# A graph layer's dense sums in float32r: one product of 512 columns in place of three, and 16 gathered blocks in place of 19

## The chip, the cores and the metric

The kernel runs on one core of a Trainium2 chip. A core has TensorE (PE in the profile, its weight loads PEld), VectorE (DVE), ScalarE (ACT), GpSimd (POOL) and SyncE (SP), each with its own instruction stream, and they meet at semaphores. The metric is the device time of one execution in microseconds; before the change it is 1061.81 us, the median of 1061.67, 1061.81 and 1062.4.

## What is computed

```python
out_deg = maximum(segment_sum(ones, src), 1);  in_cnt = segment_sum(ones, dst)
t1  = x @ W1
msg = (t1[src] + (x[src] * x[dst]) @ W2) / (sqrt(out_deg[src]) * sqrt(out_deg[dst]))
agg = segment_sum(msg, dst)
e   = where(in_cnt > 0, t1 + agg, 0) + b
e   = leaky_relu(e, 0.01);  e = e / max(norm(e), 1e-12)
out = layernorm(x + e)
```

There are 6250 nodes of 256 float32 features and 200000 edges, sorted by `dst`. Since both matrix products are linear, the kernel sums rows first. With rs = 1/sqrt(out_deg) and y = rs * x, it forms s = rs[d] * (sum of y[src] over the edges into node d) and then the block's output from u = x + s, v = x * s and u @ W1 + v @ W2.

## The kernel before

The nodes are 49 blocks of 128. The program has two stages with a change of block between them (a third, for general inputs, is skipped by a flag).

The first stage counts out-degrees: 98 histogram groups of 2048 edges, for each of which a one-hot of the low seven bits and one of the high bits are multiplied on TensorE. VectorE makes the high one-hots (L357) and, for 58 groups, the low ones (L366); for the others the low factor is a sign step made by ScalarE alone (L480) or by GpSimd and ScalarE (L298, L474). In between, VectorE makes the gather tables (L374 to L389) and the list keys (L399 to L406): for the dense blocks, 15 sets of 128 edge lists are fetched by GpSimd with indirect DMAs (L282), one per set. Each list holds the edges of two destination nodes; its keys say for every edge the source's low bits and, in one number, the destination and the source block. TensorE turns the keys, ScalarE copies them to `tab` (L487). At the end VectorE takes the degrees (L418), ScalarE the square root (L500), VectorE refines 1/sqrt into `rs` (L425).

Then y is split into three bfloat16 parts, in eight chunks of 7, 7, 7, 7, 7, 7, 4 and 3 blocks: the high part by ScalarE (L506) or VectorE (L439), the remainder by VectorE (L447), the middle part by ScalarE (L512), the low part by VectorE (L433). The parts stay in SBUF (`yp`) and each chunk is stored to `y_parts` in HBM by SyncE (L257).

The second stage has two kinds of destination blocks. For a dense block, 16 windows of 8 nodes make a matrix of edge counts, source by destination: VectorE makes one-hots of the list keys (L998: `key_hot`, then `lo_hot`, for four windows at a time, two buffers), TensorE multiplies them (L858, four matmuls a window), ScalarE copies the counts out of PSUM as float16 (L772). The next 16 slots multiply the counts with y: for each of the 49 source blocks one matmul for each of the three parts (L877), 256 columns, 257 for the last part, whose extra column of ones gives the in-degree. For the other 19 blocks, GpSimd gathers the edges' rows from `y_parts`, 128 rows of 1536 bytes per indirect DMA (L739), eight of these tiles to a group, 77 groups, in a ring of four groups; TensorE multiplies a group's rows with a one-hot of 48 destinations (48 matmuls, L840, and one for the in-degrees, L846) and VectorE adds the result to `gT` at a moving base (L976, L978).

The order of the second stage is written out as slots u = 0, 1, ...: every engine runs through the slots in its own loop, and within a slot the order of its calls is the order of its queue. TensorE does in a slot a group if one is due, a window, a sixteenth of the previous dense block's product, and steps of block ends that are due. Group g stands at slot 17 + 6g. A block end is a chain of calls spread over the slots behind the last of its sums: VectorE's u and v (L1022, L1025) after 4 slots, TensorE's transposes (L904) after 5, ScalarE's copy (L790) after 6, the weights (L916, float32, eight matmul instructions) after 7, then the activation, norm, residual and layer norm on VectorE and ScalarE after 10, 13 and 16. GpSimd's queue in this stage holds only the gathers, SyncE's only the loads of x and the stores.

```python
for s in range(SPLIT[i], SPLIT[i + 1]):
    for m in range(PARTS) if s > 0 else reversed(range(PARTS)):
        n = D + 1 if m == PARTS - 1 else D
        last = nc.tensor.matmul(g_ps[:, c % 2, 0:n], counts[:, c % 2, s, :],
                                yp_1[:, s, m * D:m * D + n], ...)
```

Of the kernel before, what the change touches and what calls it, by code (L numbers as in the profile page):

```python
# [5 lines left out]
F32 = mybir.dt.float32  # L24
BF16 = mybir.dt.bfloat16
I32 = mybir.dt.int32
U16 = mybir.dt.uint16
# [19 lines left out]
PARTS = 3  # L47
X_CHUNKS = ((0, 7), (7, 14), (14, 21), (21, 28), (28, 35), (35, 42), (42, 46), (46, 49))
HT = 16
# [6 lines left out]
HIGH_ON_ACT = (1, 2, 3, 5, 6)  # L56
# [3 lines left out]
LAST_SOONER = 3  # L60
SPAN = 7
# [4 lines left out]
def build(nc, x, src, dst, w1, w2, bias, src_t, dst_t, starts, spans, out):  # L66
# [14 lines left out]
    WQ = WB // QUARTERS  # L81
    QT = WQ * WT
    SETS = -(-BD * WB * LISTS_W // P)
# [3 lines left out]
    TAB = SETS * P  # L87
    assert TAB >= BD * WB * WT and LKEYS % 2 == 0 and LKEYS <= P
# [10 lines left out]
    with ctx:  # L99
# [26 lines left out]

        yp_1 = sb("yp_1", [P, BLOCKS, PARTS * D + 2], BF16)
        yp = yp_1[:, :, 0:PARTS * D].rearrange("p b (k d) -> p b k d", k=PARTS)
# [12 lines left out]
        s_hi = sem("s_hi"); s_r1 = sem("s_r1"); s_mid = sem("s_mid"); s_lo3 = sem("s_lo3")  # L141
        s_hi_act = sem("s_hi_act"); s_rs = sem("s_rs")
# [3 lines left out]
        s_ystore = sem("s_ystore")  # L146
# [3 lines left out]
        with ph1:  # L150
            def sb1(name, shape, dt):
                return ph1.enter_context(nc.sbuf_tensor(name, shape, dt))

            src_i = sb1("src_i", [P, TT], I32)
            dst_f = sb1("dst_f", [P, GT], F32)
            starts_i = sb1("starts_i", [P, ROW_CHUNKS], I32)

            lo2 = sb1("lo2", [P, TT, 2], BF16)
            hi2 = sb1("hi2", [P, TT, 2], BF16)
            half_lo = sb1("half_lo", [P, TT], F32)  # L160
            iota_b = sb1("iota_b", [P, P], BF16)
            iota_h = sb1("iota_h", [P, P], F16)
            ones = sb1("ones", [1, P], F32)

            lo_hot1 = sb1("lo_hot1", [P, 2, HT, P], BF16)
            lo_hotp = sb1("lo_hotp", [P, G_RING, HT, P], BF16)
            iota_half = sb1("iota_half", [P, P], BF16)
            hi_hot1 = sb1("hi_hot1", [P, HI_RING, HT, HI_COLS], BF16)
            step_sums = sb1("step_sums", [P, BLOCKS], F32)
            zeros_b = sb1("zeros_b", [P, P], BF16)  # L170
            xs = sb1("xs", [P, BLOCKS, D], F32)
            deg = sb1("deg", [P, BLOCKS], F32)
            rtmp = sb1("rtmp", [P, BLOCKS], F32)
            thr_i = sb1("thr_i", [P, SETS], I32)
# [4 lines left out]
            start_h = sb1("start_h", [P, P], F16)  # L179
            ones_w = sb1("ones_w", [P, P], BF16)  # L180
            widx = sb1("widx", [P, SETS], I32)


            words = yp_1[:, :, :].rearrange("p b e -> p (b e)").bitcast(I32)
            WWORDS = 2 * SETS * P
            wedge = words[:, 0:WWORDS].rearrange("p (s k e) -> p k s e", k=2, s=SETS)
            wbits, wkey = (words[:, i * WWORDS:(i + 1) * WWORDS].rearrange("p (k s e) -> p k s e", k=2, s=SETS)
                           for i in (1, 2))
            wkey = wkey.bitcast(F32)
            bits = words[:, WWORDS:WWORDS + 2 * TT].rearrange("p (k t) -> p k t", k=2)  # L190

            free = words[:, 3 * WWORDS:]

            ends_at = [BLOCKS * (PARTS * D + 2) // 2]

            def from_end(n):
                ends_at[0] -= n
                return words[:, ends_at[0]:ends_at[0] + n]

            lo_step = from_end(HT * P).bitcast(BF16).rearrange("p (k t n) -> p k t n", k=2, t=HT)  # L200
            differ = from_end(P).bitcast(F32)
            iota_i = from_end(P)
            start_i = from_end(P)
            in_reach = from_end(P)[0:1, 0:GROUPS].bitcast(F32)
            assert GROUPS <= P
            assert 3 * WWORDS <= ends_at[0] and 2 * TT <= 2 * WWORDS

            starts_below = free[:, 0:ROW_CHUNKS * P // 2].bitcast(BF16).rearrange("p (c w) -> p c w", w=P)
            found = free[:, ROW_CHUNKS * P // 2:]
            SW = (ROW_CHUNKS * SETS + 1) // 2  # L210
            row_i = found[:, 0:ROW_CHUNKS]
            row_bits = found[:, ROW_CHUNKS:3 * ROW_CHUNKS].rearrange("p (k c) -> p k c", k=2)
            row_h = found[:, 3 * ROW_CHUNKS:4 * ROW_CHUNKS].bitcast(F16).rearrange("p (k c) -> p k c", k=2)
            in_set, before_set = (found[:, at:at + SW].bitcast(BF16)[:, 0:ROW_CHUNKS * SETS]
                                  .rearrange("p (c s) -> p c s", s=SETS)
                                  for at in (4 * ROW_CHUNKS, 4 * ROW_CHUNKS + SW))
            assert 3 * WWORDS + ROW_CHUNKS * P // 2 + 4 * ROW_CHUNKS + 2 * SW <= ends_at[0]
# [8 lines left out]
            step_ps = ps1("step_ps", [P, 512])  # L226
            wt_ps = ps1("wt_ps", [P, 2, 512])
# [8 lines left out]
            list_batches = [(k, s, min(4, SETS - s)) for s in range(0, SETS, 4) for k in range(2)]  # L236
            turn_at = {KEYS_AT + 1 + TURN_STEP * b: b for b in range(len(list_batches))}
            kept_by = {b: next(i for i in range(2, len(stepped)) if stepped[i - 2] >= g) for g, b in turn_at.items()}

            with nc.Block() as block:  # L240
                @block.sync
                def _(sp):
# [12 lines left out]
                    for c, (b0, b1) in enumerate(X_CHUNKS):  # L255
                        sp.wait_ge(s_lo3, c + 1)
                        sp.dma_start(y_dram[b0 * P:b1 * P, :].rearrange("(c p) d -> p c d", p=P),  # L257
                                     yp_1[:, b0:b1, 0:PARTS * D]).then_inc(s_ystore, 16)
# [3 lines left out]
                def _(pool):  # L262
                    nc.gpsimd.iota(start_i[:, :], pattern=[[LIST_N, P]], base=0, channel_multiplier=0)
                    nc.gpsimd.iota(iota_i[:, :], pattern=[[1, P]], base=0, channel_multiplier=0)
                    nc.gpsimd.iota(thr_i[:, :], pattern=[[SET_N, SETS]], base=ND0, channel_multiplier=LIST_N)
# [8 lines left out]
                    nc.gpsimd.memset(ones_b[:, :], 1.0)  # L274
                    nc.gpsimd.memset(differ[:, :], 0.0)
# [28 lines left out]

                @block.vector
                def _(dve):
# [12 lines left out]
                    link(nc.vector.tensor_scalar(row_i[:, :], starts_i[:, :], float(-ND0), None, ALU.add))  # L319
                    nc.vector.tensor_single_scalar(row_bits[:, 0, :], row_i[:, :], SET_N.bit_length() - 1,  # L320
                                                   ALU.arith_shift_right)
                    link(nc.vector.tensor_single_scalar(row_bits[:, 1, :], row_i[:, :], SET_N - 1, ALU.bitwise_and))
# [68 lines left out]
                    def list_keys():  # L391
# [3 lines left out]
                        dve.wait_ge(s_half, 1)  # L395

                        turned = "p s e -> p e s"
                        edge, of_src = wedge.rearrange("p k s e -> p k e s"), wbits.rearrange("p k s e -> p k e s")
# [37 lines left out]
                    for c, (b0, b1) in enumerate(X_CHUNKS):  # L436
# [14 lines left out]
                        if c >= 1:  # L451
                            low_part(c - 1)
# [123 lines left out]
        with ph2:  # L576
# [135 lines left out]
            with nc.Block() as block:  # L712
# [18 lines left out]
                def _(pool):  # L731
# [20 lines left out]
                    for g in range(GROUPS):  # L752
                        gathers(g)
# [665 lines left out]
```

## Time and profile before

| | |
|---|---|
| time, median of three | 1061.81 us |
| span of the profiled execution, first to last instruction | 1060.4 us |
| TensorE busy | 899.2 us, 85%, 12472 matmuls |
| its weight loads | 796.4 us, 75% |
| VectorE busy | 746.1 us, 70% |
| GpSimd busy | 695.1 us, 66% |
| ScalarE busy | 480.4 us, 45% |
| chain that ended last, by engine | PE 66%, ACT 10%, DVE 9%, POOL 7%, issue 4% |
| DMA | 155.76 MB, mean 147 GB/s |

Busy time is an average over stages. The first stage, to about 160 us, is carried by VectorE and ScalarE; the split of y follows to about 199 us; the second stage takes the rest. Matmuls are pipelined, so the busy time of a group of them is more than what they add to the time; how far they stand apart is seen in the chain and the timeline. The span leaves 1.4 us to the median of the timed runs.

### The profile page before, as it was taken

Reading aid. Unit: us, or ns where it says so; the run is one execution under the profiler, and the core shown is the slowest. Engines: PE = TensorE matmul, PEld = TensorE weight load, DVE = VectorE, ACT = ScalarE, POOL = GpSimd, SP = SyncE. Lnnn points to the kernel's source line nnn. Section 1 sums busy time; section 2 is a strip of 40 time slices with the busy share of each in tenths; the row PEclk is TensorE's granted clock in tenths of the full one; section 3 lists DMA queues with packets and bytes.
Section 4 is the critical chain, followed back from the end, with each engine's and each line's share of the span. In section 5 each row is a group of like instructions: output and inputs, shape, how many; then the busy total and the mean of one; then the engine's idle time right before and its main releaser. Section 6 shows DMA issues by size and latency. Waiting matters only on the chain.

```text
span 1060.4 us, 30386 instructions
## 1 busy us (share of the span) xinstructions
PE 899.2 (85%) x12472; PEld 796.4 (75%) x12472; DVE 746.1 (70%) x1740; ACT 480.4 (45%) x1221; POOL 695.1 (66%) x678
## 2 busy tenths in 40 slices
PE   3346660299999999999999999999999999999993
PEld 2245550178888888898898888888888888888882
DVE  8998989845567667667675675675776766766742
ACT  5689997423334334334343343343433433433421
POOL 3738960377777777777777777777777777777000
PEclk9995555579999999999999999999999999999997
DMA  9200004755656666665666665666655665656100
GB/s 315 72 1 2 2 1 156 248 159 160 170 168 178 169 178 172 174 178 170 178 179 169 177 178 167 177 176 168 176 173 169 178 180 169 178 168 168 31 22 20
DMA packets 68115, 155.76 MB, mean 147 GB/s; under 512 B 12006, under 2 KB 37668, under 8 KB 67972
## 3 DMA queue, kind: packets, MB, share of 16 engines
q0 software_dynamic: 40144, 123.12, 41.0%
q1 hardware_dynamic: 27828, 30.65, 8.9%
q8 instruction: 100, 1.64, 0.6%
q14 instruction: 43, 0.35, 0.1%
HBM read 137.69 MB, written 16.03 MB: 145 GB/s over the span
## 4 chain that ended last, share of the span: by engine, by line
PE 66%; ACT 10%; DVE 9%; POOL 7%; issue 4%; DMA 1%; DVEq 1%; POOLq 0%; SPq 0%
PE g_ps L877 39%; PE grp_ps L840 8%; PE win_ps L858 8%; PE emb_ps L916 8%; POOL y_rows L739 7%; ACT yp L480 5%; ACT lo_hotp L474 4%; DVE xs L447 2%; PE uvT_ps L904 2%; DVE yp L433 1%; PE grp_ps L846 1%; DVE lo_hot L366 1%; DVE yp L329 1%; DVE hi_hot L357 1%; PE grp_ps L893 1%
## 5 line engine op out<-in xcount | busy, mean ns | idle before, releaser
L739 POOL DMA_INDIRECT y_rows<-y_parts,idx_tab x616 | 586.2, 952 | 191.3 <-issue 182.2
L877 PE MATMUL g_ps<-yp,counts 128*128 128x256 bf16 (+1 forms) x4410 | 567.8, 273 | 0.0
L877 PEld LDWEIGHTS g_ps<-yp,counts 128*128 128x128 f16 x4410 | 406.9, 98 | 48.2
L772 ACT CAST counts<-win_ps 128x392 f16<-128x392 f32 x480 | 231.2, 485 | 442.3 <-PE win_ps L858 439.1
L998 DVE TENSOR_TENSOR key_hot<-iota_w,pairs 128x1568 f16<-128x1568 f16 x120 | 116.7, 973 | 185.2 <-PE win_ps L858 183.6
L858 PE MATMUL win_ps<-key_hot,lo_hot 128*128 128x98 f16 x1920 | 167.6, 210 | 47.8 <-DVE lo_hot L998 46.8
L858 PEld LDWEIGHTS win_ps<-key_hot,lo_hot 128*128 128x128 f16 x1920 | 129.8, 99 | 67.9 <-DVE lo_hot L998 47.8
L998 DVE TENSOR_TENSOR lo_hot<-iota_w,pairs 128x2048 f16<-128x2048 f16 x120 | 146.9, 1224 | 44.7 <-PE win_ps L858 44.7
L840 PEld LDWEIGHTS grp_ps<-hot,y_rows 128*128 128x128 bf16 x3696 | 103.5, 96 | 18.0 <-issue 8.9
L840 PE MATMUL grp_ps<-hot,y_rows 128*128 128x48 bf16 x3696 | 106.4, 183 | 10.7 <-DMA y_rows<-y_parts,idx_tab 5.8
L298 POOL TENSOR_TENSOR lo_hotp<-iota_half,lo 128x2048 bf16<-128x2048 bf16 x24 | 87.8, 3688 | 26.4 <-PE step_ps L545 26.2
L916 PE MATMUL emb_ps<-w_sb,uvT 128*128 128x256 f32 x392 | 94.2, 384 | 1.6 <-ACT uvT L790 1.6
L545 PE MATMUL hist_ps<-hi_hot,lo_hot 128*128 128x50 bf16 x928 | 45.0, 212 | 41.2 <-DVE lo_hot L366 41.1
L916 PEld LDWEIGHTS emb_ps<-w_sb,uvT 128*128 128x128 f32 x392 | 71.8, 193 | 10.3 <-ACT uvT L790 1.7
L480 ACT ACTIVATE yp<-iota_b,half_lo 128x128 bf16<-128x128 bf16 x256 | 76.0, 394 | 0.0
L366 DVE TENSOR_TENSOR lo_hot<-iota_w,lo 128x2048 bf16<-128x2048 bf16 x58 | 70.5, 1216 | 6.4 <-PE hist_ps L545 6.4
L545 PEld LDWEIGHTS hist_ps<-hi_hot,lo_hot 128*128 128x128 bf16 x928 | 38.7, 114 | 46.2 <-DVE lo_hot L366 45.7
L357 DVE TENSOR_TENSOR hi_hot<-iota_w,hi 128x800 bf16<-128x800 bf16 x98 | 52.2, 565 | 0.0
L474 ACT ACTIVATE lo_hotp<-lo_hotp 128x2048 bf16<-128x2048 bf16 x24 | 44.6, 1908 | 0.0
L796 ACT ACTIVATE ysum<-emb 128x256 f32<-128x256 f32 x49 | 20.5, 418 | 37.3 <-DVE emb L1052 37.3
L744 POOL MEMSET yp<- 128x98 bf16 x1 | 0.2, 187 | 49.6 <-POOLq L240 49.6
L790 ACT COPY uvT<-uvT_ps 128x512 f32<-128x512 f32 x49 | 28.9, 590 | 4.2 <-PE uvT_ps L904 4.2
(136 smaller groups left out, 738.6 us busy)
## 6 DMA issues: line engine op xcount, KB each, us to landing
y_rows<-y_parts,idx_tab POOLq DMA_INDIRECT x616
y_parts<-yp SPq DMA_DIRECT2D x6, 1344.0 KB, 5.1
xs<-in_x_dram SPq DMA_DIRECT2D x1, 6144.0 KB
xb<-in_x_dram SPq DMA_DIRECT2D x48, 128.0 KB
out_dram<-o_sb SPq DMA_DIRECT2D x48, 128.0 KB
src_i<-in_src_t_dram SPq DMA_DIRECT2D x1, 784.0 KB, 4.5
y_parts<-yp SPq DMA_DIRECT2D x1, 768.0 KB, 4.4
y_parts<-yp SPq DMA_DIRECT2D x1, 576.0 KB, 5.6
```

What stands on the lines that cost most here:

```text
L298: nc.gpsimd.tensor_tensor(lo_hotp[:, i % G_RING, :, :].rearrange("p t (c two) -> p t c two", two=2), iota_half[:, :].rearrange("p (c two) ...
L366: last = nc.vector.tensor_tensor(lo_hot1[:, i % 2, :, :].rearrange("p t (c two) -> p t c two", two=2), iota_bps[:, :].rearrange("p (c two) ...
L474: last = nc.scalar.activation(low, low, ACT.Sign)
L480: last = nc.scalar.activation(lo_step[:, k % 2, t, :], iota_b[:, :], ACT.Sign, bias=half_lo[:, g * HT + t:g * HT + t + 1])
L545: last = nc.tensor.matmul(into[:, 0:HI_COLS], low[:, t, :], hi_hot1[:, g % HI_RING, t, :], start=False, stop=False)
L739: nc.gpsimd.indirect_dma_start(out=y_rows[:, g % RING, t, :], out_offset=None, in_=y_dram[:, :], in_offset=bass.IndirectOffsetOnAxis(ap=id ...
L772: nc.scalar.copy(counts[:, c % 2, :, i * WN:(i + 1) * WN], win_ps[:, i % 2, 0:KEYS].rearrange("p (d s) -> p s d", s=BLOCKS)).then_inc(s_cn ...
L840: nc.tensor.matmul(grp_ps[:, at + h * W:at + (h + 1) * W], y_rows[:, g % RING, t, of:of + P], hot[:, g % 2, t, :], start=(t == 0 and m == ...
L858: last = nc.tensor.matmul(win_ps[:, i % 2, t * LKEYS:(t + 1) * LKEYS], lo_hot[:, (i // WQ) % 2, of, :], key_hot[:, (i // WQ) % 2, of, :], ...
L877: last = nc.tensor.matmul(g_ps[:, c % 2, 0:n], counts[:, c % 2, s, :], yp_1[:, s, m * D:m * D + n], start=(s == 0 and m == PARTS - 1), sto ...
L916: last = nc.tensor.matmul(emb_ps[:, 0:D], uvT[:, i * H + h, :], w[:, h, :], start=(i == 0 and h == 0), stop=(i == 1 and h == H - 1))
L998: last = nc.vector.tensor_tensor(hots[:, Q % 2, :, :].rearrange("p t (c two) -> p t c two", two=2), iota_ps[:, 0:cols].rearrange("p (c two ...
```

## The change

y gets two forms. In SBUF stay two parts of 12 bits in float32r (`yp`, 512 columns a source block); the counts are float32r too, and a source block costs one matmul of 512 columns. Its two halves of 256 are summed at the block's end: ScalarE scales the low half (`low_sums`), VectorE adds the high half, u and v. For the gathers the three bfloat16 parts go through a staging buffer of three chunks to HBM. The split is done anew: VectorE or GpSimd scales x, ScalarE takes the first, middle and high parts, VectorE the remainder and the last part, GpSimd the low half. In-degrees no longer come from the sums: the lists of all 49 blocks are fetched (25 sets), and before the split VectorE makes masks from their keys (`list_masks`, three passes over the 3200 keys a partition of 8 and of 17 sets; `edges_met`, four operations over 520 columns), 49 small matmuls sum them, and the flag is set there. Blocks gathered are 16, dense ones 33; a group (65 of them) stands at slot 17 + 7.9 g. The ring of gathered rows is seven units of two tiles, and each unit is given back by itself. One-hots of keys are made for two windows at a time in three buffers. The program asks for a descriptor area of 4096 bytes.

```diff
-RING = 4
+UNIT = 2
+RING = 7
-NEAR = 4
+NEAR = 3
-GATHER_BLOCKS = 19
+GATHER_BLOCKS = 16
-SLOTS_A_GROUP = (60, 10)
+SLOTS_A_GROUP = (79, 10)
+STAGE = 3
+Y_ON_POOL = (2, 4, 6)
+HOT_WINDOWS = 2
+HOT_RING = 3
+PAIR_RING = 4
-    SETS = -(-BD * WB * LISTS_W // P)
+    SETS = -(-BLOCKS * LISTS_B // P)
+        yp = sb("yp", [P, BLOCKS, HALVES * D], F32R)
...
@@ GpSimd, first stage @@
+                    pool.wait_ge(s_rs, 1)
+                    for c in Y_ON_POOL:
+                        b0, b1 = X_CHUNKS[c]
+                        for b in range(b0, b1):
+                            last = nc.gpsimd.tensor_scalar(xs[:, b, :], xs[:, b, :], rs[:, b:b + 1], None, ALU.mult)
+                        last.then_inc(s_yp, 1)
+                    for c, (b0, b1) in enumerate(X_CHUNKS):
+                        pool.wait_ge(s_high, c + 1)
+                        nc.gpsimd.tensor_tensor(yp[:, b0:b1, D:HALVES * D], xs[:, b0:b1, :],
+                                                yp[:, b0:b1, 0:D].bitcast(F32), ALU.subtract).then_inc(s_low, 1)
...
@@ VectorE, first stage @@
+                    def list_masks():
+                        dve.wait_ge(s_wtc, len(list_batches))
+                        for at, keys, step in ((slice(0, GSETS * P), tab_g[:, :], 1.0),
+                                               (slice(GSETS * P, SETS * P), tab[:, 0, :], float(BLOCKS))):
+                            nc.vector.tensor_single_scalar(masks[:, at, 1], keys, step, ALU.is_ge).then_inc(s_mask, 1)
...
+                    def edges_met():
+                        dve.wait_ge(s_masks, 1)
+                        link(nc.vector.tensor_single_scalar(mine[:, :], dst_f[:, 0:GROUPS * TILES], float(ND0), ALU.is_lt))
...
+                    list_masks()
+                    edges_met()
                     dve.wait_ge(s_histall, 1)
...
+                    def remainder(c):
+                        b0, b1 = X_CHUNKS[c]
+                        dve.wait_ge(s_p0, c + 1)
+                        if c >= 2:
+                            dve.wait_ge(s_p2, c - 1)
+                        nc.vector.tensor_tensor(rest[:, c % 2, 0:b1 - b0, :], xs[:, b0:b1, :],
+                                                stage[:, c % STAGE, 0:b1 - b0, 0:D], ALU.subtract).then_inc(s_r, 1)
...
+                    scaled(0)
+                    for c in range(CHUNKS):
+                        if c + 1 < CHUNKS and c + 1 not in Y_ON_POOL:
+                            scaled(c + 1)
+                        remainder(c)
+                        if c >= 1:
+                            last_part(c - 1)
+                        if c == 4:
+                            in_degrees()
+                    last_part(CHUNKS - 1)
+                    flag()
...
@@ ScalarE, first stage @@
+                    def first_part(c):
...
+                        if c >= STAGE:
+                            act.wait_ge(s_ystore[c % STAGE], c // STAGE * 16)
+                        nc.scalar.copy(stage[:, c % STAGE, 0:b1 - b0, 0:D], xs[:, b0:b1, :]).then_inc(s_p0, 1)
...
+                    first_part(0)
+                    for c in range(CHUNKS):
+                        if c + 1 < CHUNKS:
+                            first_part(c + 1)
+                        middle_part(c)
+                        if c >= 1:
+                            high_half(c - 1)
+                    high_half(CHUNKS - 1)
...
@@ second stage @@
-            counts = sb2("counts", [P, 2, BLOCKS, P], F16)
+            counts = sb2("counts", [P, 2, BLOCKS, P], F32R)
...
-                            for m in range(PARTS) if s > 0 else reversed(range(PARTS)):
-                                n = D + 1 if m == PARTS - 1 else D
-                                last = nc.tensor.matmul(g_ps[:, c % 2, 0:n], counts[:, c % 2, s, :],
-                                                        yp_1[:, s, m * D:m * D + n],
-                                                        start=(s == 0 and m == PARTS - 1),
-                                                        stop=(s == BLOCKS - 1 and m == PARTS - 1))
+                            last = nc.tensor.matmul(g_ps[:, c % 2, :], counts[:, c % 2, s, :], yp[:, s, :],
+                                                    start=(s == 0), stop=(s == BLOCKS - 1))
...
+                        for q in range(UNITS):
+                            k = g * UNITS + q
+                            pe.wait_ge(s_rows[k % RING], (k // RING + 1) * (16 * UNIT))
...
+                            nc.vector.scalar_tensor_tensor(out=uv[:, 1, :], in0=g_ps[:, b % 2, 0:D],
+                                                           scalar=rs[:, at:at + 1], in1=low_sum[:, :],
+                                                           op0=ALU.mult, op1=ALU.add).then_inc(s_whole, 1)
+                            dve.wait_ge(s_whole, b + 1)
+                            nc.vector.tensor_tensor(uv[:, 0, :], uv[:, 1, :], xb[:, e, :], ALU.add)
+                            nc.vector.tensor_tensor(uv[:, 1, :], uv[:, 1, :], xb[:, e, :], ALU.mult).then_inc(s_uv, 1)
...
-    nc = _bacc.Bacc("TRN2", target_bir_lowering=False, num_devices=1)
+    nc = _bacc.Bacc("TRN2", target_bir_lowering=False, num_devices=1, dynamic_dma_scratch_size=4096)
```

## Rows read from the trace of the kernel before

**Rows 1.** The chain of waits, 300 to 326 us: start, duration, what
```profile
304.49 3.02 DMA y_rows<-y_parts,idx_tab
...
310.34 1.73 PE emb_ps L916 x8
...
319.47 0.18 PE win_ps L858 x4
319.66 0.99 PE g_ps L877 x9
320.65 0.44 PE uvT_ps L904 x4
321.09 1.21 PE grp_ps L840 x48
```

**Rows 2.** Busy time by stretch: length, PE, PEld, DVE, ACT, POOL, clock, DMA
```profile
56.00:160.00 104.00, 62.72 (x1345) 56.40 (x1345) 94.27 (x131) 99.11 (x208) 75.14 (x21) 0.65 0.01 2
...
600.00:700.00 100.00, 97.95 (x1320) 86.94 (x1319) 67.58 (x182) 37.85 (x105) 75.84 (x80) 1.00 0.61 175
```

**Rows 3.** The gathers' line, L739: duration ns, first and last start, waits
```profile
L739 POOL DMA_INDIRECT y_rows<-y_parts,idx_tab x616: 942/946/1206, 205.5 to 979.9; - x154
...
  issue: 182.2, 598
  PE grp_ps L846: 7.0, 17
```

**Rows 4.** Groups of instructions by line, second stage: busy us, mean ns, idle before
```profile
L877 PEld LDWEIGHTS g_ps<-yp,counts 128*128 128x128 f16 x4410 | 406.9, 98 | 48.2
L772 ACT CAST counts<-win_ps 128x392 f16<-128x392 f32 x480 | 231.2, 485 | 442.3 <-PE win_ps L858 439.1 <-issue 1.9
...
L998 DVE TENSOR_TENSOR lo_hot<-iota_w,pairs 128x2048 f16<-128x2048 f16 x120 | 146.9, 1224 | 44.7 <-PE win_ps L858 44.7
...
L998 DVE TENSOR_TENSOR key_hot<-iota_w,pairs 128x1568 f16<-128x1568 f16 x120 | 116.7, 973 | 185.2 <-PE win_ps L858 183.6 <-ACT pairs L761 1.1
...
L916 PE MATMUL emb_ps<-w_sb,uvT 128*128 128x256 f32 x392 | 94.2, 384 | 1.6 <-ACT uvT L790 1.6
...
L916 PEld LDWEIGHTS emb_ps<-w_sb,uvT 128*128 128x128 f32 x392 | 71.8, 193 | 10.3 <-ACT uvT L790 1.7
```

**Rows 5.** The timeline of the first stage, GpSimd and VectorE, around the list fetches
```profile
15.96 1.11 POOL L282 DMA_INDIRECT yp<-in_spans_dram,widx  x1 [12.88 <-DVE widx L347]
...
33.77 0.95 POOL L282 DMA_INDIRECT yp<-in_spans_dram,widx  x1 [0.30 <-issue]
...
68.57 3.61 POOL L298 TENSOR_TENSOR lo_hotp<-iota_half,lo 128x2048 bf16<-128x2048 bf16 x1 [19.66 <-PE step_ps L545]
...
41.52 4.02 DVE L399 TENSOR_SCALAR yp<-yp 128x1920 int32<-128x1920 int32 x1
...
57.79 0.57 DVE L357 TENSOR_TENSOR hi_hot<-iota_w,hi 128x800 bf16<-128x800 bf16 x1
```

**Rows 6.** Groups of instructions by line, first stage: busy us, mean ns, idle before
```profile
L298 POOL TENSOR_TENSOR lo_hotp<-iota_half,lo 128x2048 bf16<-128x2048 bf16 x24 | 87.8, 3688 | 26.4 <-PE step_ps L545 26.2
...
L433 DVE TENSOR_TENSOR yp<-xs,yp 128x1792 bf16<-128x1792 f32 x6 | 12.1, 2020 | 0.0
L512 ACT CAST yp<-xs 128x1792 bf16<-128x1792 f32 x6 | 10.1, 1680 | 7.3 <-DVE xs L447 7.3
```

**Rows 7.** The timeline from the degrees to the first gather
```profile
158.85 0.21 DVE L418 TENSOR_SCALAR deg<-hist_ps 128x49 f32<-128x49 f32 x1 [4.89 <-PE hist_ps L571]
...
161.15 1.93 DVE L439 TENSOR_SCALAR yp<-xs,rs 128x256 bf16<-128x256 f32 x7
...
205.47 0.97 POOL L739 DMA_INDIRECT y_rows<-y_parts,idx_tab  x1 [2.24 <-DMA y_parts<-yp]
```

**Rows 8.** The chain of waits at the end of the split
```profile
199.12 5.57 DMA y_parts<-yp
```

**Rows 9.** The timeline of the last products
```profile
1034.70 2.50 PE L877 MATMUL g_ps<-yp,counts 128*128 128x256 bf16 x21
```

More of the change, by code:

```diff
@@ L24 @@
 F32 = mybir.dt.float32
+F32R = mybir.dt.float32r
 BF16 = mybir.dt.bfloat16
 I32 = mybir.dt.int32
-U16 = mybir.dt.uint16
 F16 = mybir.dt.float16
@@ L173, in build @@
             rtmp = sb1("rtmp", [P, BLOCKS], F32)
+            degrees = sb1("degrees", [P, BLOCKS], F32)
+            met_sum = sb1("met_sum", [P, 1], F32)
+            in_sums = sb1("in_sums", [P, 2], F32)
+            in_edges = sb1("in_edges", [P, 1], F32)
+            ones_f = sb1("ones_f", [P, 1], F32)
+            ones = sb1("ones", [1, P], F32)
             thr_i = sb1("thr_i", [P, SETS], I32)
@@ L203, in build @@
[L203 to L212, printed above, removed]
@@ new lines, in build @@
+            zeros_b = sbh("zeros_b", [P, P], BF16)
+            differ = sbh("differ", [P, P], F32)
+            step_sums = sbh("step_sums", [P, BLOCKS], F32)
+            lo_hot1 = sbh("lo_hot1", [P, 2, HT, P], BF16)
+            lo_hotp = sbh("lo_hotp", [P, G_RING, HT, P], BF16)
+            lo_step = sbh("lo_step", [P, 2, HT, P], BF16)
+            hi_hot1 = sbh("hi_hot1", [P, HI_RING, HT, HI_COLS], BF16)
+            hist.close()
+            BX = max(b1 - b0 for b0, b1 in X_CHUNKS)
+            stage = sb1("stage", [P, STAGE, BX, PARTS * D], BF16)
@@ L220, in ps1 @@
+            rest = sb1("rest", [P, 2, BX, D], F32)
             def ps1(name, shape):
@@ L572, in _ @@
                                      start=False, stop=True).then_inc(s_histall, 1)
+                    pe.wait_ge(s_masks, 1)
+                    for b in range(BLOCKS):
+                        last = nc.tensor.matmul(in_ps[:, b:b + 1],
+                                                masks[:, b * LISTS_B:(b + 1) * LISTS_B, :].rearrange("p l i -> p (l i)"),
+                                                ones_b[:, :], start=True, stop=True)
+                    last.then_inc(s_indeg, 1)
+                    pe.wait_ge(s_insum, 1)
+                    nc.tensor.matmul(in_ps[0:1, P:P + 1], in_edges[:, :], ones_f[:, :],
+                                     start=True, stop=True).then_inc(s_inall, 1)
         ph2 = ExitStack()
@@ L768, in keep_counts @@
                         act.wait_ge(s_win, u + 1)
+                        if i == 0 and c == 1:
+                            for slot in range(STAGE):
+                                act.wait_ge(s_ystore[slot], 16 * len(range(slot, CHUNKS, STAGE)))
                         if i == 0 and c >= 2:
@@ L804, in row_std @@
                         nc.scalar.activation(std[:, e:e + 1], veps[:, e:e + 1], ACT.Sqrt).then_inc(s_std, 1)
-                    pair_up(0)
-                    pair_up(1)
+                    for Q in range(PAIR_RING):
+                        pair_up(Q)
                     for u in range(ALL):
@@ L815, in _ @@
                                 block_sums(ends[n][2])
+                        for n in ends_due(u, 1):
+                            if ends[n][1] == DENSE:
+                                low_sums(n)
                         for n in ends_due(u, 6):
```

450 lines of the change are left out of this document (219 added, 231 removed).

## The prediction

> **What bounds the kernel now.** I read the chain of waits first, then the stretch table, then the gathers' own line. From about 305 us on the chain is TensorE without a gap: windows of four matmuls in 0.18 us, dense products at 0.99 us for nine (0.111 each), a gathered group's 48 in 1.21, four transposes in 0.44, the weights of a block end in 1.73. Just ahead of that stretch it is GpSimd, whose last tile lands 3.02 us after its issue [rows 1]. The stretch table has TensorE busy 98 of 100 us in the middle of the stage, GpSimd 76, VectorE 68, at clock 1.00 [rows 2]. GpSimd's 76 looks like slack and is none: 598 of its 616 gathers waited for nothing but 0.30 us of issue, only 7 us in all for TensorE, and 616 of them run from 205.5 to 979.9 [rows 3], so (979.9-205.5)/615 = 1.259 us each. Two engines stand at their limit together: eight gathers take 10.07 us, and six slots of TensorE do too. A change that helps one gains only until the other ends it.
>
> **TensorE.** A dense block's source now costs one matmul of 512 columns instead of three of 256: 33 x 49 = 1617 instead of 4410. The trace has no float32r. Nearest rows: a float32 matmul of 256 columns is two instructions, eight in 1.73 us, so 0.216 each [rows 1, 4]. A product of 512 columns read in one pass streams as long as two bf16 ones of 256, 0.22 us. Bounds: 0.21 below; above 0.216 + 0.110 = 0.33 if its weight load (the four float32 transposes of 128 columns take 0.110 us each [rows 1]) stands in front of it instead of beside it; 4 x 0.108 = 0.43 if a float32r column costs half of what a float32 one does (0.432 us for 256). I take 0.216: the float32 loads of the weights matmuls, 193 ns against 98 for f16 [rows 4], lie wholly beside their matmuls, as eight in 1.73 us leave no gap.
>
> A group of gathers now comes every 7.9 slots. TensorE in it: windows 7.9 x 0.18 = 1.42; products 7.9 x 49/16 x 0.216 = 5.23; the group 1.21; block ends 7.9 x 49/544 x (1.73 + 0.44) = 1.54; sum 9.40. The same sum for now (6 x 0.18 + 6 x 147/16 x 0.111 + 1.21 + 0.11 + 6 x 49/496 x 2.17) is 9.80 where 10.07 were used, 2.7% unaccounted; with that, 9.65. GpSimd keeps 10.07. So GpSimd becomes the bound and TensorE waits about 0.4 us a group for rows.
>
> **Gathers.** 16 blocks make 65 groups, 520 tiles: 520 x 1.259 = 654.8 us where 774.4 were, -120. The ring falls from 32 tiles to 14, 17.5 us of lead; with the last tile of a group landing 4 us after its start this holds while TensorE is early. For places where it is late after a block end I allow 4 us (bounds 0 and 25).
>
> **VectorE and ScalarE in the stage.** The one-hots come for two windows at a time. Their durations fit 0.153 us + 0.52 ns a column (973 and 1224 ns [rows 4]), so 0.56 + 0.69 = 1.25 for two windows, 0.63 a slot instead of 0.55. A dense end gets one more operation (about 0.4 us, 33 times), a group loses three sums and one addition. VectorE now works 0.676 x 1.68 = 1.14 us a slot; after, about 1.05 to 1.15 of 1.27. It is covered, closely: queued behind its waits are the next one-hots, for which TensorE waits. ScalarE has 0.49 us of counts a slot [rows 4] and gains 33 small copies; covered.
>
> **First stage.** ScalarE is its bound from 56 to 160 us (99 of 104 us, VectorE 94) [rows 2]. Three edits lie on this path. (1) 25 list fetches instead of 15 on GpSimd's queue: (33.77-15.96)/14 = 1.27 each [rows 5], so the last starts at 15.96 + 1.1 + 24 x 1.27 = 47.5 (1.1 for the sets' one-hots ahead, twice 490 elements more at 1.13 ns, the rate of [rows 6]) and lands near 51.5; VectorE comes for them at 42.6. The list keys took 41.5 to 57.8, 16.3 us for 15 sets, in turned order; for 25 sets straight through I take 12 (bounds 10 and 27), end 63.5, +5.7. ScalarE waits only for the third of the five operations, which I put at +4; four more list tables to copy, 0.5 each by the rate of its casts [rows 6], add 2: +6 in all (bounds 0 and 15). GpSimd's low factors start 12.7 us later; after the first three it idles 19.7 us now [rows 5], so nothing. (2) Masks and reached edges on VectorE behind its last one-hot: three passes over 3200 elements and four operations over 520 at 1.13 ns an element (2.02 us for 1792 [rows 6]), 10.8 + 2.4 = 13.2, of which 4.9 us are the idle time ahead of the degrees [rows 7]: +8 (bounds 3 and 13). So 1/sqrt is ready at 161.15 + 14 = 175.
>
> (3) The split. Now 44.3 us from there to the first gather (161.15 to 205.47 [rows 7]). After, VectorE scales 31 blocks (1.93 us for 7) and subtracts twice over 12544 elements (2.02 for 1792): 8.6 + 28.3 = 37; ScalarE copies three times (1.68 for 1792 [rows 6]): 35; GpSimd scales 18 blocks and subtracts once, at 1.80 ns an element (3688 ns for 2048) 8 + 22.6 = 31, but each chunk only behind ScalarE's high half. A staging buffer of three chunks adds a wait: the first part of chunk c+3 waits for the store of chunk c (5.6 us, [rows 8]), behind it on ScalarE wait the middle parts and high halves. Walked through in these orders from 0: chunk 0 is scaled at 1.9, its first part ready at 3.7, remainder 5.8, middle part 7.5, last part 9.7 (behind chunk 1's remainder), stored at 15.3; so chunk 3's first part ends at 17.0, its remainder at 18.8, its last part at 26.6, its store at 32, and chunk 6's first part at 33; the last part of chunk 7 ends at 43, the last high half at 44 and GpSimd's subtractions, each behind its high half, at 49; then the change of block, the smaller memset and the first issue, about 4. First gather 53 us after 1/sqrt (bounds 44 and 65), at 228: +23 with (1) and (2).
>
> The Trainium skill (GPSIMD Engine Reference, Elementwise — side-by-side cycle accounting) gives 4497 ns for GpSimd's float32 addition of 2048 elements, and its Key points say that GpSimd shares its SBUF interfaces with VectorE and contends with operations of two inputs there; no row here shows a float32 one, the 16-bit one took 3688 beside a VectorE that worked 94 of 104 us. By the page's figure the subtractions cost 27.6 instead of 22.6 us, as an estimate, and the split ends 2 us later.
>
> **Tail.** Now 80.5 us lie behind the last gather. After: landing 4, the rest of the group 0.3, 18 slots to the last product 18 x 0.66 + 0.4 = 12.3, two or three block ends 5.4, then as now from the last product (1034.70 + 21 x 0.111 = 1037.0 [rows 9]) to 1060.4, 23.4, plus 0.8 for the low sums: 46. -34.
>
> **Sum.** -120 + 4 + 23 - 34 = -127 on a span of 1060.4: 933; the runs' median lies 1.4 above the span, 935.
>
> **Rivals.**
> - A: a second bound close by. VectorE's 1.15 of 1.27 us a slot, with its waits, or TensorE at 0.25 a product, makes a slot 1.33 instead of 1.27: 544 x 0.06 = +33, 968; a setup at its upper bounds adds 20. For: VectorE's place in front of the windows. Against: it works 68 of 100 us now and TensorE's chain shows no wait for it.
> - B: other side. The float32r weight load stands ahead of each product: 0.326. Group 1.027 x (4.17 + 24.2 x 0.326) = 12.4 us; 65 groups 806 instead of 655, and the 18 slots 6 more: 935 + 157 = 1092, slower by 30. It decides the sign from 0.31 a product on. For: float32 loads take twice the f16 ones. Against: the eight weights matmuls hide theirs.
> - C: float32r at half of float32: 0.43. Group 15.0, 975 + 12: 1267. For: nothing shown reads float32 in one pass at full rate, except perhaps the transposes (0.110 us for 128 columns, which is also what two passes would take).
> - D: the products hold, but less comes of it because gathers slow down: the program now asks for a smaller area for the queue's descriptors (4096). If a gather took 1.4 us, 520 x 0.14 = +73: 1008. For: nothing in the trace; 14 tiles in flight are under half of what the ring now allows.
>
> The Trainium skill (TensorE: Matmul & The Clock Gate, Weight-path perf modes) says that the fast weight load is off for float32 inputs. By that rule the load grows, which is rival B's premise; the trace agrees with the longer load (193 against 98 ns) and does not show that it is exposed.
>
> **Chances.** Forecast 0.68, its own range 912 to 955; A 0.16; B 0.07; C 0.04; D 0.04; the rest below 912 (a setup at its lower bounds). A measurement of this kernel tells 0.2%, 2 us, from no change. Faster 0.88, the same 0.01, slower 0.11 (B and C). The range reaches down to 908 and up through A to 990.
>
> **What would show it.** Right: eight gathers still in 10.0 us and none waiting; TensorE's products 0.216 apart with short waits for rows; first gather near 228; last product near 907. Wrong: GpSimd waiting for TensorE (then the products or VectorE bind), products 0.3 apart, a first gather beyond 245, windows waiting for one-hots.

## The result, and the profile after

The changed kernel takes 997.5 us (median of four runs, 997.25 to 997.75) where the kernel before takes 1061.8: ratio 0.939, 95% interval 0.938 to 0.941. It is faster by 64 us; forecast were 935 us, and the time lies just above the range of 908 to 990. The profiled execution has a span of 995.5 us. Against the prediction's points it divides so:

| | predicted | measured | difference |
|---|---|---|---|
| 1/sqrt ready | 175 | 179.0 | +4 |
| from there to the first gather (split) | 53 | 73.5 | +20.5 |
| first to last gather | 659 | 687.8 | +29 |
| last gather to the end | 46 | 55.2 | +9 |

The chain of waits in the middle of the second stage (start, duration, what; the last three rows are from the tail: the last gathered group, then products that follow each other without windows) answers to [rows 1]:

```profile
607.41 1.21 PE grp_ps L933 x48
608.62 0.18 PE win_ps L950 x4
608.80 0.77 PE g_ps L963 x3
609.57 0.20 PE win_ps L950 x4
609.77 0.98 PE g_ps L963 x4
...
950.91 1.21 PE grp_ps L933 x48
...
956.00 4.19 PE g_ps L963 x18
...
960.62 1.40 PE g_ps L963 x6
```

TensorE is still the chain. A bare slot (one window and its products, without a group or a block end) is 0.18 + 0.77 = 0.95 to 0.97 us, where 0.18 + 3 x 0.216 = 0.83 were reckoned. The gathers' line beside [rows 3], then two stretches beside [rows 2]:

```profile
L819 POOL DMA_INDIRECT y_rows<-y_parts,idx_tab x520: 940/946/1206, 252.5 to 940.3; - x174
...
  issue: 138.7, 453
  PE grp_ps L933: 53.4, 67
```

```profile
56.00:160.00 104.00, 56.84 (x1244) 51.73 (x1245) 98.16 (x124) 93.90 (x196) 80.99 (x23) 0.75 0.01 2
...
600.00:700.00 100.00, 99.27 (x1051) 75.64 (x1050) 75.02 (x186) 51.25 (x155) 70.28 (x74) 1.00 0.58 166
```

A gather itself is as it was (946 ns, 0.30 us of issue), but GpSimd now waits 53.4 us for TensorE to give back rows. TensorE is busy 99 of 100 us at the same clock, 1.00; VectorE with 75 and ScalarE with 51 have room. In the first stage VectorE has become the busiest, 98 of 104 us, and ScalarE waits. The timeline of VectorE and GpSimd (start, duration, operation, count, idle time before), the list keys first, then the split:

```profile
50.16 2.42 DVE L409 TENSOR_SCALAR wbits<-words 128x2176 int32<-128x2176 int32 x1 [8.14 <-DMA words<-in_spans_dram,widx]
...
67.50 0.57 DVE L371 TENSOR_TENSOR hi_hot<-iota_w,hi 128x800 bf16<-128x800 bf16 x1
...
179.02 6.42 DVE L473 TENSOR_SCALAR xs<-xs,rs 128x256 f32<-128x256 f32 x14
...
210.50 3.87 DVE L498 TENSOR_TENSOR in_edges<-in_sums,met_sum 128x1 f32<-128x1 f32 x1
...
216.22 5.80 DVE L487 TENSOR_TENSOR stage<-rest,stage 128x1792 bf16<-128x1792 f32 x1
221.94 11.96 DVE L473 TENSOR_SCALAR xs<-xs,rs 128x256 f32<-128x256 f32 x3
...
179.09 31.32 POOL L313 TENSOR_SCALAR xs<-xs,rs 128x256 f32<-128x256 f32 x18 [17.52 <-DVE rs L465]
210.38 23.37 POOL L317 TENSOR_TENSOR yp<-xs,yp 128x1792 fp32r<-128x1792 f32 x5
...
252.52 1.03 POOL L819 DMA_INDIRECT y_rows<-y_parts,idx_tab  x1 [0.98 <-issue]
```

Three things are to be seen. VectorE stands 8.14 us for the last list fetch, and its keys end at 67.5. GpSimd's scaling takes 31.3 us for 18 blocks, 1.74 us each on average (the median is 0.947, the longest 4.29). And from 210.4 on, when GpSimd subtracts, VectorE's operations stretch: an operation on one element a partition lasts 3.87 us, three scalings 11.96.

### The profile page after: what moved, and what is told of

Read it like the earlier page. It is cut to its first block, busy times and chain, and to the rows that moved or that the text cites. A ratio compares the mean times of both kernels' runs of the same rounds, so it can differ in the third digit from the quotient of the medians.

```text
span 995.5 us, 24105 instructions
## 1 busy us (share of the span) xinstructions
PE 792.4 (80%) x9235; PEld 612.6 (62%) x9235; DVE 755.0 (76%) x1572; ACT 531.8 (53%) x1412; POOL 680.2 (68%) x616
## 4 chain that ended last, share of the span: by engine, by line
PE 60%; DMA 3%; DVE 3%; issue 3%; POOL 3%; ACT 1%; DVEq 0%; SPq 0%; POOLq 0%
PE g_ps L963 34%; PE win_ps L950 9%; PE emb_ps L997 8%; PE grp_ps L933 7%; POOL y_rows L819 3%; DMA y_rows<-y_parts,idx_tab 2%; PE uvT_ps L985 2%; DMA xb<-in_x_dram 1%; ACT counts L852 1%; PE grp_ps L975 0%; DVE key_hot L1062 0%; DVE lo_hot L1062 0%; ACT squares L885 0%; DVE emb L1122 0%; DVE stats L1124 0%
## 5 line engine op out<-in xcount | busy, mean ns | idle before, releaser
L819 POOL DMA_INDIRECT y_rows<-y_parts,idx_tab x520 | 497.7, 957 | 192.1 <-issue 138.7
L963 PE MATMUL g_ps<-yp,counts 128*128 128x512 f32 x1617 | 504.3, 422 | 0.0
L852 ACT CAST counts<-win_ps 128x392 fp32r<-128x392 f32 x528 | 254.5, 484 | 294.5 <-PE win_ps L950 288.1
L963 PEld LDWEIGHTS g_ps<-yp,counts 128*128 128x128 f32 x1617 | 266.2, 190 | 25.9
L1062 DVE TENSOR_TENSOR key_hot<-iota_w,pairs 128x784 f16<-128x784 f16 x264 | 148.6, 563 | 165.7 <-PE win_ps L950 159.2
L950 PE MATMUL win_ps<-key_hot,lo_hot 128*128 128x98 f16 x2112 | 186.6, 211 | 41.4 <-DVE lo_hot L1062 37.3
L1062 DVE TENSOR_TENSOR lo_hot<-iota_w,pairs 128x1024 f16<-128x1024 f16 x264 | 179.5, 680 | 0.0
L543 ACT ACTIVATE lo_step<-iota_b,half_lo 128x128 bf16<-128x128 bf16 x256 | 76.2, 406 | 0.0
L838 ACT COPY pairs<-tab 128x32 f16<-128x32 f16 x264 | 58.0, 221 | 9.4 <-PEq L243 9.4
L313 POOL TENSOR_SCALAR xs<-xs,rs 128x256 f32<-128x256 f32 x18 | 31.3, 1757 | 17.5 <-DVE rs L465 17.5
```

What stands on the lines that cost most here:

```text
L543: last = nc.scalar.activation(lo_step[:, k % 2, t, :], iota_b[:, :], ACT.Sign, bias=half_lo[:, g * HT + t:g * HT + t + 1])
L819: nc.gpsimd.indirect_dma_start(out=y_rows[:, k % RING, t, :], out_offset=None, in_=y_dram[:, :], in_offset=bass.IndirectOffsetOnAxis(ap=id ...
L838: nc.scalar.copy(pairs[:, Q % PAIR_RING, :, :, :], tab[:, :, Q * HT2:(Q + 1) * HT2].unsqueeze(3).to_broadcast([P, 2, HT2, 2])).then_inc(s_ ...
L852: nc.scalar.copy(counts[:, c % 2, :, i * WN:(i + 1) * WN], win_ps[:, i % 2, 0:KEYS].rearrange("p (d s) -> p s d", s=BLOCKS)).then_inc(s_cn ...
L950: last = nc.tensor.matmul(win_ps[:, i % 2, t * LKEYS:(t + 1) * LKEYS], lo_hot[:, Q % HOT_RING, of, :], key_hot[:, Q % HOT_RING, of, :], st ...
L963: last = nc.tensor.matmul(g_ps[:, c % 2, :], counts[:, c % 2, s, :], yp[:, s, :], start=(s == 0), stop=(s == BLOCKS - 1))
```

## Experiments

Each kernel starts from the changed one (997.5 us) unless it says otherwise; the ratios are to the kernel before on the same chip, whose median stayed between 1061.1 and 1062.3.

**Two slots' products in one batch.** Does the batch cost, or the product?

```diff
+                        if i % 2 != 1:
+                            return
-                        if i == 0:
+                        if i == 1:
                             pe.wait_ge(s_cnt, (c + 1) * WB)
...
-                        for s in range(SPLIT[i], SPLIT[i + 1]):
+                        for s in range(SPLIT[i - 1], SPLIT[i + 1]):
```

> TensorE does the products of two slots together, in every second slot (six or seven in one batch). Theory T1 (the first float32 weight load of a batch, 190 ns, stands exposed behind the windows' short matmuls, 0.12 us a batch, and TensorE so bounds the stage): half of the 544 batches go, 272 x 0.12 = -33 us of TensorE, of which the gathers let about 29 through before GpSimd binds (10.07 us a group): about 968 us, a batch of six in 1.42 us. Rival R1 (VectorE's one-hots or ScalarE's copies pace the slots): no change, 997. Rival R2 (the products themselves take 0.257, load or not): no change, a batch of six in 1.54.

Measured 973.8 us (ratio to before 0.9175, 0.916 to 0.919). The chain of this kernel, then its gathers' line:

```profile
603.44 0.38 PE win_ps L950 x8
603.81 1.46 PE g_ps L965 x6
```

```profile
L819 POOL DMA_INDIRECT y_rows<-y_parts,idx_tab x520: 940/946/1179, 252.6 to 918.7; - x174
...
  PE grp_ps L933: 33.5, 65
```

R1 falls, since a change of TensorE's order alone gave 24 us, and so does R2 as it was put. But six products take 1.46, not 1.42: with 0.77 for three and 0.98 to 1.00 for four that is 0.23 a product and 0.07 a batch, and not 0.216 and 0.12. The 18 products of the tail say the same by themselves: 4.19 / 18 = 0.233. So T1 has the extra of a batch right and its size wrong, and the product itself is slower than the forecast's.

**Four slots' products in one batch**, the same edit with 4 for 2.

> As the kernel with pairs, but the products of four slots together (12 or 13 in one batch). T1: three quarters of the 544 exposed loads go, -49 us of TensorE, but GpSimd binds at 10.07 us a group: 964 to 968, GpSimd waits for TensorE under 10 us in all. If the longer batches make the windows' counts late, it is slower than with pairs. R1, R2: 997.

Measured 1027.2 us (0.968, 0.9664 to 0.9696), slower by 30. The waits of TensorE and GpSimd from 260 to 930 us (waited for: us in total, times, longest), and its chain:

```profile
PE win_ps L950 <- ACT counts L852: 29.0, 62, 0.5
...
POOL y_rows L819 <- PE grp_ps L933: 75.7, 61, 7.5
```

```profile
603.17 0.20 PE win_ps L950 x4
...
603.39 0.49 ACT counts L852
...
604.02 0.65 PE win_ps L950 x8
604.67 2.86 PE g_ps L965 x12
```

The case that the expectation named last: four windows now follow each other, there are two buffers for them, and each copy of counts takes ScalarE 0.49 us; TensorE waits for them 62 times. In the changed kernel the same wait comes to 2.0 us:

```profile
PE win_ps L950 <- ACT counts L852: 2.0, 4, 0.8
```

Twelve products take 2.86 us, 0.232 each with 0.07 over. The 29.0 us are not the whole of it: three batches in four lose their 0.07, 29 us together, and still the gathers take 28.5 us longer (252.6 to 968.9). The rest of the loss was not traced.

**The same products in bfloat16.**

```diff
-        yp = sb("yp", [P, BLOCKS, HALVES * D], F32R)
+        yp = sb("yp", [P, BLOCKS, HALVES * D], BF16)
-            counts = sb2("counts", [P, 2, BLOCKS, P], F32R)
+            counts = sb2("counts", [P, 2, BLOCKS, P], BF16)
```

(Left out here: unused tiles that keep the other tiles where they were, and GpSimd's subtraction reading the new type.)

> The matrix of counts and both halves of y are bfloat16 instead of float32r, same shapes and order; the sums of the dense blocks lose precision. T1: the weight load is 98 ns, a batch of three takes 0.66 to 0.70 us instead of 0.77, the stage falls to GpSimd's pace, 965 to 970 us. Rival R3 (each batch pays for the change from windows to products, whatever the type): 0.77 stays, 997.

Measured 957.7 us (two runs). Chain, then the gathers' line:

```profile
602.71 0.18 PE win_ps L952 x4
602.89 0.65 PE g_ps L965 x3
...
916.13 3.88 PE g_ps L965 x18
```

```profile
L821 POOL DMA_INDIRECT y_rows<-y_parts,idx_tab x520: 942/946/1188, 250.5 to 904.1; - x174
```

Three products in 0.65 and 18 in 3.88: 0.216 each and nothing over, in the same order behind the same windows. So neither the extra of a batch nor the slower product belongs to the shape or the order (R3 falls); both belong to float32r. And with products at 0.216 the gathers take 653.6 us, 5 less than predicted: the prediction's balance of the two engines was right, its price was not. The time is below the expected 965 because the tail (51.1 us) and the split (70.8 us) are shorter too.

**Each product as two of 256 columns.**

```diff
-                            last = nc.tensor.matmul(g_ps[:, c % 2, :], counts[:, c % 2, s, :], yp[:, s, :],
+                            for of in (0, D):
+                                last = nc.tensor.matmul(g_ps[:, c % 2, of:of + D], counts[:, c % 2, s, :],
+                                                        yp[:, s, of:of + D], ...)
```

> Each product of 512 columns becomes two of 256 with the same weights, so each weight load stands behind a matmul of 256 columns (0.108 us). T1 (a float32 load of 190 ns is hidden only as far as the matmul ahead of it is long): each takes 0.19 instead of 0.108, a batch of three 1.15 us instead of 0.77, the stage 24.2 x 0.165 = 4.0 us a group longer, about 1230 us. R3 (a fixed cost a batch): 0.77 stays, 997 us.

Measured 1002.1 us. It is a single run, so the readings are taken from its chain and not from the total; in the middle and in the tail:

```profile
602.50 0.18 PE win_ps L950 x4
602.68 0.79 PE g_ps L964 x6
...
959.38 4.32 PE g_ps L964 x36
```

T1's account of the load falls as it was put: 36 float32 loads behind matmuls of 256 columns pass in 0.120 us each, though each is recorded with 189 ns. The record overlaps its neighbours, and a load costs next to nothing openly behind 256 columns. The 0.07 is seen only behind a window's short float16 matmuls; six products behind four float32 transposes take 1.40 us in the changed kernel, 0.233 each and nothing over. That the 0.07 is the load, too long for the short matmul ahead of it, fits this, but so does a price for the step from 16-bit to float32 operands: no run parts the two. A column of float32r costs 4.32 / (36 x 256) = 0.469 ns here and 4.19 / (18 x 512) = 0.455 ns in one product; of bfloat16 0.421. So the slower product goes by columns and not by loads: twice the loads, and twice the matmuls, add 3%, and about as much is added with 16-bit operands (two of 256 columns at 0.111 [rows 1] for one of 512 at 0.216).

**VectorE scales all of y.**

```diff
-Y_ON_POOL = (2, 4, 6)
+Y_ON_POOL = ()
```

> Split of y: VectorE scales all eight chunks, GpSimd only subtracts the low halves. Theory T2 (GpSimd's scaling at 1757 ns a block is slow, and VectorE hardly advances beside GpSimd's operations): VectorE's scaling is 49 x 0.277 = 13.6 us, the low halves start some 20 us earlier; from 1/sqrt to the first gather about 60 us instead of 73.5, the whole about 984 us. Rival R4 (the staging ring and its stores, or ScalarE's three copies, pace the split): 70 to 74 us, 995 to 997. In the first part of the split, where GpSimd is idle, VectorE's remainder should take 2.0 us for 1792 elements.

Measured 993.5 us (0.9355, 0.934 to 0.9371): T2 missed by 10 us; the split takes 71.8 us (179.07 to 250.83), within the 70 to 74 of R4, whose time was missed by 1.5. Its timeline:

```profile
192.00 8.02 POOL L317 TENSOR_TENSOR yp<-xs,yp 128x1792 fp32r<-128x1792 f32 x1 [30.40 <-ACT yp L586]
200.63 4.14 POOL L317 TENSOR_TENSOR yp<-xs,yp 128x1792 fp32r<-128x1792 f32 x1 [0.61 <-ACT yp L586]
...
192.24 2.02 DVE L481 TENSOR_TENSOR rest<-xs,stage 128x1792 f32<-128x1792 f32 x1
194.17 2.02 DVE L487 TENSOR_TENSOR stage<-rest,stage 128x1792 bf16<-128x1792 f32 x1
196.11 9.34 DVE L473 TENSOR_SCALAR xs<-xs,rs 128x256 f32<-128x256 f32 x7
```

GpSimd's first subtraction lasts 8.02 us, of which VectorE's two subtractions beside it run at their usual 2.02 until 196.1; then GpSimd gets its 4 us, and 4.14 for the next, and VectorE's scaling, 1.9 us otherwise, stands: 9.34. One of the two works at a time. That gave T2': what they do adds up. Here 13.6 (scaling) + 28.3 (remainder and last part) + 49 blocks at 4 / 7 = 0.57, 28, + 3 to the first gather = 73, where 71.8 are measured.

**GpSimd out of the split**: VectorE makes the low halves and, in the first kernel, scales everything (`Y_ON_POOL = ()`); in the second ScalarE scales the three chunks that GpSimd had.

```diff
-                        nc.gpsimd.tensor_tensor(yp[:, b0:b1, D:HALVES * D], xs[:, b0:b1, :], ...)
+                    def low_half(c):
+                        b0, b1 = X_CHUNKS[c]
+                        dve.wait_ge(s_high, c + 1)
+                        nc.vector.tensor_tensor(yp[:, b0:b1, D:HALVES * D], xs[:, b0:b1, :], ...)
...
                         if c in Y_ON_POOL:      # ScalarE's first_part, second kernel only
+                            for b in range(b0, b1):
+                                last = nc.scalar.activation(xs[:, b, :], xs[:, b, :], ACT.Copy, scale=rs[:, b:b + 1])
```

> As the former, and VectorE subtracts the low halves too; GpSimd has nothing in the split. T2: VectorE then works 13.6 + 3 x 14.1 = 56 us and no operation of it is slowed; about 62 us from 1/sqrt to the first gather, 986 us; if GpSimd's subtractions cost VectorE more time than it takes to do them itself, it is faster than the former kernel. R4: 70 to 74 us, 995 to 997.

> ScalarE scales the three chunks that GpSimd scaled (18 blocks at about 0.4 us, 7.5 us), VectorE the others, and VectorE subtracts the low halves. T2: VectorE 8.6 + 42 = 51 us, ScalarE 35 + 7.5 = 43; about 56 us from 1/sqrt to the first gather, 980 us. R4: 70 us or more, 995.

Measured 979.3 us (0.9222, 0.9206 to 0.9237) and 975.1 us (0.9184, 0.9168 to 0.9199). Both are faster than T2 expected, by 7 and 5 us. From 1/sqrt to the first gather 57.7 and 53.6 us. VectorE takes on 49 blocks of subtraction that GpSimd had, and the split ends 16 to 20 us sooner. In the second kernel:

```profile
179.04 3.77 DVE L464 TENSOR_SCALAR xs<-xs,rs 128x256 f32<-128x256 f32 x14
...
211.16 0.16 DVE L495 TENSOR_TENSOR in_edges<-in_sums,met_sum 128x1 f32<-128x1 f32 x1
...
232.66 0.97 POOL L825 DMA_INDIRECT y_rows<-y_parts,idx_tab  x1 [0.97 <-issue]
```

Fourteen scalings take 3.77 us instead of 6.42, the small operation 0.16 instead of 3.87. R4 falls: the staging ring, its stores and ScalarE's copies are the same or more here.

**Idle GpSimd work beside that split.** T2' measured by itself: the last kernel, with spare operations on GpSimd from 1/sqrt on.

```diff
+                    for i in range(21):                  # 18 in the second kernel
...
+                        nc.gpsimd.tensor_tensor(pad[:, i % 4, :], w1_sb[:, 0, :], w2_sb[:, 0, :], ALU.subtract)
+                        nc.gpsimd.tensor_scalar(pad[:, i % 4, :], w1_sb[:, 0, :], rs[:, i:i + 1], None, ALU.mult)   # second kernel
```

> The kernel in which ScalarE scales three chunks and VectorE subtracts the low halves (split 53.6 us), and GpSimd, idle there, makes 21 subtractions of 256 float32 elements into a spare tile that nobody reads. Theory T2' (GpSimd's float32 subtractions and VectorE's operations of the split run in turn, not side by side): 21 x 0.57 = 12 us more until the first gather, 65 us, VectorE's operations with holes of 0.6 us or more between or in them. Rival R5 (only bandwidth, or only VectorE's scaling suffers): 54 to 57 us.

> The same with 18 scalings of 256 float32 elements by a scalar a partition, the operation that GpSimd had in the split. T2': if a scaling holds VectorE off as long as it runs (1757 ns), 31 us more, 85 us; if only for the time of its reads, as the change's split suggests (73.5 = 37 of VectorE + 28 of GpSimd's subtractions + 4, little left for 18 scalings), 0 to 8 us more, 54 to 62. In either case a scaling takes over 1.2 us beside VectorE.

Measured 985.2 and 979.8 us (two runs each) against 975.1. With subtractions:

```profile
179.06 10.40 DVE L470 TENSOR_SCALAR xs<-xs,rs 128x256 f32<-128x256 f32 x14
...
179.10 20.54 POOL L315 TENSOR_TENSOR pad<-w_sb 128x256 f32<-128x256 f32 x21 [17.50 <-DVE rs L462]
...
242.12 0.97 POOL L831 DMA_INDIRECT y_rows<-y_parts,idx_tab  x1 [0.97 <-issue]
```

With scalings:

```profile
179.24 6.42 DVE L470 TENSOR_SCALAR xs<-xs,rs 128x256 f32<-128x256 f32 x14
...
179.30 31.12 POOL L315 TENSOR_SCALAR pad<-w_sb,rs 128x256 f32<-128x256 f32 x18 [17.53 <-DVE rs L462]
...
238.22 1.02 POOL L831 DMA_INDIRECT y_rows<-y_parts,idx_tab  x1 [0.98 <-issue]
```

Work that nobody waits for moves the first gather by 9.5 and 5.6 us: on average 0.45 us for a subtraction of 256 elements and 0.31 for a scaling, paid by VectorE. R5's time falls for subtractions (63.1 us against 54 to 57), though most of the loss lies in VectorE's scalings. The scalings' 1.73 us (31.12 / 18) is a mean that holds waiting, and only the mean bears out the expected "over 1.2 us"; their durations (least, median, longest), and a stretch of them beside VectorE:

```profile
L315 POOL TENSOR_SCALAR pad<-w_sb,rs x18: 940/947/4292, 179.3 to 209.5; 128x256 f32<-128x256 f32 x18
...
194.28 5.22 POOL L315 TENSOR_SCALAR pad<-w_sb,rs 128x256 f32<-128x256 f32 x2
...
194.85 2.01 DVE L478 TENSOR_TENSOR rest<-xs,stage 128x1792 f32<-128x1792 f32 x1
196.78 2.02 DVE L484 TENSOR_TENSOR stage<-rest,stage 128x1792 bf16<-128x1792 f32 x1
```

A scaling that runs through is recorded with 0.947 us, 17.0 for all 18; the other 14 fall where VectorE subtracts at its usual 2.0: two scalings last 5.22 us there. VectorE's loss lies almost whole in its own scalings (14 in 6.42 us for 3.77). There the two engines do overlap in part: GpSimd's first five scalings end after 4.80 us of these 6.42. So here too one operation holds off the other, but not always for the whole of its recorded time. How long a scaling lasts with VectorE idle no run shows.

**Both remedies, and the list keys later.**

```diff
-KEYS_AT = 16
+KEYS_AT = 24
```

> Products in batches of two slots together with the former split. The two stages don't overlap, so the gains add: 973.8 - 17 = 957 us. If the rings start the second stage from another state, the difference to the sum shows it.

> The kernel with pairs and the split without GpSimd, and the list keys eight histogram groups later (before group 24 instead of 16). Theory T3 (VectorE's 8.1 us of waiting for the last list fetch, and ScalarE's 16.0 us behind it, are on the path to 1/sqrt): 1/sqrt at 171 instead of 179, 945 us. Rival R6 (ScalarE makes the time good later, or the keys meet another wait): 179, 953.

Measured 953.2 us (0.8978, 0.8963 to 0.8993) for batches of two slots with the split that leaves GpSimd out (4 us better than expected, and within 2 of the two gains as measured: 997.5 - 23.7 - 22.4 = 951.4), and 946.1 us (0.891, 0.8895 to 0.8925) with the keys at group 24. In the latter:

```profile
51.60 2.41 DVE L400 TENSOR_SCALAR wbits<-words 128x2176 int32<-128x2176 int32 x1
...
172.28 3.77 DVE L464 TENSOR_SCALAR xs<-xs,rs 128x256 f32<-128x256 f32 x14
```

The keys begin without a wait and 1/sqrt comes 6.9 us earlier (179.19 with the keys at group 16): T3, R6 falls. This version is faster than both kernels, by 51 us than the changed one.

## Why the prediction was wrong

**What held.** The direction and the kind of gain: 520 gathers instead of 616 at an unchanged 946 ns and 0.30 us (rival D falls; GpSimd's ring was never the matter), and a second stage in which GpSimd and TensorE lie so close that a twentieth more on one of them decides. VectorE's one-hots and ScalarE's copies stayed covered, contrary to the first part of rival A: TensorE is busy 99 of 100 us and waits 2.0 us in all for counts from 260 to 930 us.

**The step that failed first: "I take 0.216" for the product, and that its load lies wholly beside it.** Measured are 0.233 a product and 0.06 to 0.07 a batch behind the windows. In the prediction's own sum of a group: windows 1.42, products 24.2 x 0.233 = 5.64, loads 7.9 x 0.07 = 0.55, group 1.21, block ends 1.54, together 10.36, times its 1.027 for what is not accounted 10.6; measured 687.8 / 65 = 10.58. The forecast had 9.65 and let GpSimd bind at 10.07. This is the second part of rival A (TensorE at 0.25 a product; 0.77 / 3 = 0.257), which also gave its slot of 1.33 (10.58 / 7.9 = 1.34); it had chance 0.16. B's mechanism, a load in the open, may be the 0.07, once a batch and not once a product; that reading is argued, not shown. The value was taken from eight weights matmuls in 1.73 us, which are float32 behind float32, and from bf16 products behind each other; no row that it shows has a float32 load behind a 98-column matmul, and the bound above (0.33) was put on every product or on none. The same price lies in the tail: with bfloat16 products it is 4.1 us shorter (51.1 for 55.2), of the +9. Most of the +9 stands in one place: from the last gather (940.3) to the end of its group (952.12) 11.8 us pass where landing and group were put at 4.3, because TensorE came to the group only at 950.91.

**The step that failed second: the split, walked through with GpSimd's 31 us beside VectorE's 37.** They don't lie beside each other. VectorE 37, GpSimd's subtractions at 0.45 (spare ones) to 0.57 a block 22 to 28, its 18 scalings at 0.31 a further 5.6, and 3 to the first gather are 68 to 74; measured 73.5. With GpSimd out of it the split takes 57.7, and 53.6 where ScalarE helps. The prediction named the Trainium skill (GPSIMD Engine Reference, Key points) on shared interfaces, but added 2 us for GpSimd's slower subtraction alone and nothing for VectorE. The Trainium skill says more in SBUF — State Buffer (SBUF: two separate sides): the pair of ports that VectorE and GpSimd share is an exclusive lock, held for a whole instruction, and the loser stands still. The 8.02 and 9.34 us above agree with it; VectorE's 14 scalings beside the spare ones do not in full, as in their 6.42 us both engines get on.

**Also off: GpSimd's scaling**, taken at 8 us for 18 blocks (1.80 ns an element, from a 16-bit operation) and recorded at 31.3: 17.0 at the median of 0.947, the rest standing beside VectorE. So GpSimd's subtractions began at 210.4. Handing the scaling to VectorE, which then has 5 us more, gained 4. The two steps, 29 us in the gathers and 20.5 in the split, together put the time beyond the range; either one alone would have left it inside.

**The first stage** was nearly right (+18 for +14). The list keys took 17.3 us and not 12, so that they ended at 67.5 and not 63.5; the wait for the last fetch, 8.1 us, was seen in the prediction as part of +5.7. The later keys, which last 19.2 us, take away this wait alone, and it cost 6.9 us of the path. The masks took 11.9 of the 13.2 reckoned.

**Still open:** why a float32r column takes 0.455 ns and a bfloat16 one 0.421 at the same granted clock (1.00 from 300 to 900 us in both). The runs show that it goes by columns; they don't tell the reading of the wider operand from the multiplication. Whether the 0.07 is the load or the change of type is open as well.

## What to carry to other kernels

When two engines bind within a few per cent of each other, the forecast is as good as the price of the new instruction: bound it for its neighbours too (what stands in front of its weight load), and let the range follow both cases. Before giving GpSimd elementwise work "beside" VectorE, add the two times as a first bound instead of taking the larger, and read a recorded duration by its median: the mean can hold waiting. Put work behind a transfer so far down the queue that the transfer has landed: eight groups later cost nothing and gave 7 us.

## What the hardware showed that was not expected

- One float32r product of 512 columns takes 0.233 us where bfloat16 takes 0.216, and the first behind matmuls of 98 columns 0.07 more. A record of 189 ns for a float32 weight load is no price: 36 loads behind 256 columns pass in 0.120 us each.
- GpSimd and VectorE hold each other off on float32 operations in SBUF, so that an operation on one element a partition can last 3.87 us; in this split a spare subtraction of 256 elements cost VectorE 0.45 us on average, a spare scaling 0.31.
- GpSimd scales 256 float32 elements by a scalar a partition in 0.947 us, longer than it takes to subtract two tiles of that size (0.767 us; medians, both beside VectorE). The means, 1.73 and 0.98 us, hold the time in which it stands.
